# Six wide gate pieces of an MoE layer's unrouted tiles are computed between the two routed halves

### Which function is being tuned?

```python
x = x + _layernorm(_attn(_layernorm(x)))        # gated linear recurrence
x = x + _layernorm(_ffn(_layernorm(x)))
# _ffn: T = 4096 tokens, H = 128, E = 32 experts, I = 96, K = 4
scores = jax.nn.sigmoid(x @ gate_w.T)
_, topk_ids = jax.lax.top_k(scores + e_bias[None, :], K)
topk_w = jnp.take_along_axis(scores, topk_ids, axis=1)
topk_w = topk_w / jnp.sum(topk_w, axis=1, keepdims=True)
combine = jnp.zeros((T, E), jnp.float32).at[jnp.arange(T)[:, None], topk_ids].add(topk_w)
g = jnp.einsum('th,ehi->tei', x, w1)
u = jnp.einsum('th,ehi->tei', x, w3)
a = jax.nn.silu(g) * u * combine[:, :, None]
out = jnp.einsum('tei,eih->th', a, w2)
```

### Which lines change?

For the first six wide pieces, TensorE makes both gates, ScalarE the silu and VectorE the product of silu and second gate in a block that each engine runs after its last slot of half 0 and before its first of half 1. The products are kept in six parts of the second half's buffer for gathered rows. In the last stage VectorE multiplies them by the shares in place, TensorE adds their outputs behind the gates of pieces 6 and 7, and the loop runs over the other 42 pieces. The work on gathered rows is tied to other piece numbers, and part of it follows the loop.

```diff
 
+        EARLY = 6
+        early = [yk[1][:, TH[1] - 5:, :, :].rearrange("p j k c -> p (j k c)")[:, e * WIDE[0]:(e + 1) * WIDE[0]] for e in range(EARLY)]
+
         w2p = xn2_all[:, 0:PIECES, :]
         accT = [gx[:, 0:WIDE[0]], hn[:, 0:WIDE[1] // P, :].rearrange("p j c -> p (j c)")]
         acc = [hT[:, 0:WIDE[0]].rearrange("p (j c) -> p j c", c=C), hn[:, WIDE[1] // P:2 * WIDE[1] // P, :]]
...
 
+            def gate_piece(e):
+
+                i, here = place(e)
+                act.wait_ge(d_gu, 2 * e + 1 + e // PIECES)
+                ge(act, d_act, free_for(e))
+                act.activation(silu_e[i][:, here], gates_of(e)[0], ACT.Silu).then_inc(d_silu, 1)
+
             def slot(h, t, i, on):
 
...
                     slot(h, most[h] * BODY + 3 * BODY + t, t, stages(left=t))
+                if h == 0:
+                    for e in range(EARLY):
+                        gate_piece(e)
...
 
-                if e < TH[0]:
-                    weighted(e // GT, e % GT)
-                if 15 <= e < 19:
-                    weighted(GH, e - 15)
-                if e == 19:
+                if EARLY <= e < EARLY + TH[0]:
+                    weighted((e - EARLY) // GT, (e - EARLY) % GT)
+                if 19 <= e < 23:
...
+                    weighted(5, (e - 31) // 2)
+                if e == 42:
                     root_last(1)
                     root_last(2)
-                if 40 <= e < 44:
-                    norm_last(4 + (e - 40) // 2, 1, e % 2)
-                if e in (44, 45):
-                    weighted(6, e - 44)
+                if 44 <= e < 48:
+                    norm_last(4 + (e - 44) // 2, 1, e % 2)
 
             def turned_back(n):
 
                 act.wait_ge(d_y, PIECES * (n + 1))
                 act.copy(accT[n], ps_out[n]).then_inc(d_turn, 1)
 
-            for e in range(HALVES * PIECES):
-                i, here = place(e)
-                act.wait_ge(d_gu, 2 * e + 1 + e // PIECES)
-                ge(act, d_act, free_for(e))
-                act.activation(silu_e[i][:, here], gates_of(e)[0], ACT.Silu).then_inc(d_silu, 1)
+            for e in range(EARLY, HALVES * PIECES):
+                gate_piece(e)
                 between(e)
             act.preload_act_table(ACT.Sqrt)
+            for j in range(by_act(6)):
+                weighted(6, j)
             turned_back(1)
             for j in range(by_act(7)):
...
 
+            def early_piece(e):
+
+                i, here = place(e)
+                dve.wait_ge(d_silu, e + 1)
+                dve.wait_ge(d_gu, 2 * e + 2)
+                dve.tensor_tensor(early[e], silu_e[i][:, here], gates_of(e)[1], ALU.mult).then_inc(d_act, 1)
+
             for h in range(HALVES):
                 if h:
                     for n in range(10, 16):
@@ -1320,6 +1337,9 @@
                         slot(h, q * BODY + BODY + i, q + (i + 1) // BODY, i, stages())
                 for t in range(3):
                     slot(h, most[h] * BODY + 3 * BODY + t, most[h] + 2, t, stages(left=t))
+                if h == 0:
+                    for e in range(EARLY):
+                        early_piece(e)
 
             def sums(g, n):
...
 
-                if 4 <= e < 16:
-                    sums(e // 4 - 1, e % 4)
-                if e in (14, 15):
-                    sums(3, 2 * e - 28)
-                    sums(3, 2 * e - 27)
-                if e == 20:
+                if EARLY + 4 <= e < EARLY + 16:
+                    sums((e - EARLY) // 4 - 1, (e - EARLY) % 4)
+                if e in (20, 21):
+                    sums(3, 2 * e - 40)
+                    sums(3, 2 * e - 39)
+                if e == 24:
...
-                if e == 42:
+                if e == 45:
                     add_d(0)
-                if 42 <= e < 46:
-                    weigh_in_6(e - 42)
-                if e == 45:
-                    add_last(4)
-                if e == 46:
-                    add_last(5)
-                if e == 47:
-                    two_sums(6, by_act(6))
+                if 45 <= e < 48:
+                    weigh_in_6(e - 45)
 
             done = 3 * (G - 2)
...
@@ -1443,19 +1457,26 @@
                 dve.scalar_tensor_tensor(out=rows[:, 0:n, 0, :], in0=rows[:, 0:n, 0, :], scalar=1.0, in1=rows[:, 0:n, 1, :],
                                          op0=ALU.mult, op1=ALU.add).then_inc(c_sum, 1)
 
-            dve.wait_ge(v_share, 11)
-            for e in range(HALVES * PIECES):
+            for e in range(EARLY):
+
+                dve.wait_ge(d_share, e // 3 + 1)
+                dve.tensor_tensor(early[e], early[e], share_place(e), ALU.mult).then_inc(d_in, 1)
+            for e in range(EARLY, HALVES * PIECES):
 
                 i, here = place(e)
                 dve.wait_ge(d_silu, e + 1)
-                if e == 0:
-                    dve.wait_ge(d_gu, 2)
+                if e == EARLY:
+                    dve.wait_ge(d_share, EARLY // 3 + 1)
                 dve.tensor_tensor(in_e[i][:, here], silu_e[i][:, here], share_place(e), ALU.mult).then_inc(d_in, 1)
                 dve.wait_ge(d_in, e + 1)
                 dve.wait_ge(d_gu, 2 * e + 2)
-                ge(dve, d_y, free_for(e))
+                ge(dve, d_y, free_for(e) if e > EARLY + 1 else 0)
                 dve.tensor_tensor(act_e[i][:, here], in_e[i][:, here], gates_of(e)[1], ALU.mult).then_inc(d_act, 1)
                 between(e)
+            weigh_in_6(3)
+            add_last(4)
+            add_last(5)
+            two_sums(6, by_act(6))
             done += 2 * K
             dve.wait_ge(c_sum, done + 1)
...
             most = [steps_value(pe, 0)]
+
+            w1s, w3s = (w13[:, n, :, :].rearrange("c e i -> c (e i)") for n in range(2))
+
+            def piece_at(e):
+                q, m = e % PIECES // 3, e % 3
+                return slice(q * QUAD * I + m, (q + 1) * QUAD * I, I // PART), PASS[e // PIECES]
+
+            def early_gates(e):
+
+                at, tokens = piece_at(e)
+                ge(pe, d_act, free_for(e))
+                pe.matmul(gates_of(e)[0], w1s[:, at], xd[:, tokens], start=True, stop=True).then_inc(d_gu, 1)
+                pe.matmul(gates_of(e)[1], w3s[:, at], xd[:, tokens], start=True, stop=True).then_inc(d_gu, 1)
 
             def expert(i, b):
                 return pe.snap(experts[i % BODY][b], min_val=0, max_val=E - 1)
@@ -1766,6 +1800,10 @@
                 for t in range(FIXED[h]):
                     if h == 0 and t == 20:
                         most.append(steps_value(pe, 1))
+                    if h and t < 2:
+                        pe.wait_ge(d_silu, EARLY - 1 + t)
+                    if h and 0 < t < 3:
+                        pe.wait_ge(d_act, EARLY - 2 + t)
                     if h and t == 3:
                         wait_apart(pe, b_yc[0], most[0] * BODY + 3 * BODY)
                     slot(h, t, t // BODY, t % BODY, stages(t))
@@ -1774,34 +1812,34 @@
                         slot(h, q * BODY + BODY + i, q + 1, i, stages())
                 for t in range(BODY):
                     slot(h, most[h] * BODY + 3 * BODY + t, most[h] + 3, t, stages(left=t))
-
-            pe.wait_ge(s_w2p, 16 * QUAD)
+                if h == 0:
+                    for e in range(EARLY):
+                        early_gates(e)
+
             pe.wait_ge(v_share, 11)
-            w1s, w3s = (w13[:, n, :, :].rearrange("c e i -> c (e i)") for n in range(2))
 
             def shares_of(q):
                 n, q_in = divmod(q, E // QUAD)
-                pe.matmul(share_place(3 * q), owners[:, q_in * QUAD:(q_in + 1) * QUAD, :].rearrange("p e b -> p (e b)"),
+                return pe.matmul(share_place(3 * q), owners[:, q_in * QUAD:(q_in + 1) * QUAD, :].rearrange("p e b -> p (e b)"),
                           thirds[:, PASS[n]], start=True, stop=True)
 
             def gate_pieces(e):
-                n, q, m = e // PIECES, e % PIECES // 3, e % 3
-                at = slice(q * QUAD * I + m, (q + 1) * QUAD * I, I // PART)
+                at, tokens = piece_at(e)
                 ge(pe, d_act, free_for(e))
-                pe.matmul(gates_of(e)[0], w1s[:, at], xd[:, PASS[n]], start=True, stop=True).then_inc(d_gu, 1)
-                if e == 0:
-                    shares_of(0)
-                if m == 1 and e < PIECES:
+                pe.matmul(gates_of(e)[0], w1s[:, at], xd[:, tokens], start=True, stop=True).then_inc(d_gu, 1)
+                if e % 3 == 1 and e < PIECES:
+                    ge(pe, d_in, EARLY if e < EARLY + 3 else 0)
                     shares_of(e // 3 + 1)
-                pe.matmul(gates_of(e)[1], w3s[:, at], xd[:, PASS[n]], start=True, stop=True).then_inc(d_gu, 1)
+                pe.matmul(gates_of(e)[1], w3s[:, at], xd[:, tokens], start=True, stop=True).then_inc(d_gu, 1)
 
             def out_piece(e):
                 n, piece = divmod(e, PIECES)
                 i, here = place(e)
-                pe.wait_ge(d_act, e + 1)
```

(102 more changed lines are left out.)

### Where does the old version spend its time?

One profiled execution on the slowest core, in us unless ns is written; L12 is line 12 of the kernel. 1 busy time (PEld: TensorE's weight loads), 2 busy tenths in 40 slices (PEclk: granted clock), 3 DMA queues, 4 the chain that ended last, 5 costly groups with the idle time before them and its releaser, 6 DMA issues.

```text
span 339.9 us, 6533 instructions
## 1 busy us (share of the span) xinstructions
PE 273.1 (80%) x1489; PEld 218.5 (64%) x1490; DVE 251.8 (74%) x952; ACT 215.5 (63%) x562; POOL 235.2 (69%) x273
## 2 busy tenths in 40 slices
PE   4665575674464989999978999999999999999950
PEld 2233243452343878898867989888776776899720
DVE  3789687787976578795465979744569987977796
ACT  6939779888815545555533556555588678865752
POOL 4397777767777777777745777777777777777500
PEclk9976789876755999999995999999999999999985
DMA  4999999961113456677645999886511211422222
GB/s 111 326 306 286 278 281 277 302 173 47 48 49 115 134 168 198 200 210 211 188 141 162 228 263 282 224 217 179 151 49 46 53 49 46 128 76 54 68 66 63
DMA packets 83999, 54.81 MB, mean 161 GB/s; under 512 B 8032, under 2 KB 80512, under 8 KB 83968
## 3 DMA queue, kind: packets, MB, share of 16 engines
q1 hardware_dynamic: 57472, 30.85, 33.4%
q0 software_dynamic: 6912, 14.17, 14.7%
q10 hardware_dynamic: 19584, 9.44, 9.7%
HBM read 25.07 MB, written 29.36 MB: 160 GB/s over the span
## 4 chain that ended last, share of the span: by engine, by line
PE 43%; POOL 22%; DVE 11%; issue 10%; ACT 8%; DMA 4%; SPq 1%; POOLq 0%; ACTq 0%; DVEq 0%
POOL xs_dram L433 22%; PE bank L1793 7%; PE bank L1804 7%; PE bank L1798 7%; PE bank L1724 7%; PE bank L1760 4%; PE bank L1719 3%; DMA xb<-xs_dram 2%; PE bank L1741 2%; PE bank L1568 2%; DVE st L786 1%; DVE hT L946 1%; DMA wi_raw<-in_L_attn_Wi_dram 1%; ACT ti_tr L505 1%; PE bank L1561 1%
## 5 line engine op out<-in xcount | busy, mean ns | idle before, releaser
L442 POOL DMA_INDIRECT yk<-ys_dram,row_ys x108 | 106.6, 987 | 39.0 <-issue 26.7
L433 POOL DMA_INDIRECT xs_dram<-xn_all,row_xs x108 | 108.1, 1001 | 35.9 <-issue 32.3
L1724 PE MATMUL bank<-w,xbT 128*128 x288 | 61.6, 338 | 0.0
L681 ACT COPY xbT<-bank 128x256 f32<-128x256 f32 x72 | 26.9, 373 | 37.0 <-PE bank L1719 35.6
L1192 DVE TENSOR_TENSOR act_a<-silu,bank 128x192 f32<-128x192 f32 x72 | 25.3, 351 | 31.2 <-ACT silu L684 29.0
L1724 PEld LDWEIGHTS bank<-w,xbT 128*128 128x128 f32 x288 | 47.1, 197 | 0.2
L1760 PE MATMUL bank<-w2s,aT 96*128 x288 | 45.6, 281 | 0.1
L1719 PE MATMUL bank<-ident,xb 128*128 128x128 f32 x144 | 30.5, 289 | 10.6 <-DMA xb<-xs_dram 10.5
L1760 PEld LDWEIGHTS bank<-w2s,aT 96*128 96x128 f32 x288 | 37.7, 191 | 1.9 <-issue 1.4
L1804 PE MATMUL bank<-at_at,xn_all 128*128 128x384 f32 (+1 forms) x96 | 34.9, 446 | 3.4 <-DVE at_at L1457 3.3
L684 ACT ACTIVATE silu<-bank 128x192 f32<-128x192 f32 x72 | 23.9, 332 | 20.2 <-PE bank L1724 19.2
(11 more groups left out here) (225 smaller groups left out, 509.1 us busy)
## 6 DMA issues: line engine op xcount, KB each, us to landing
xb<-xs_dram SPq DMA_DIRECT2D x144, 64.0 KB
ys_dram<-yb ACTq DMA_DIRECT2D x72, 128.0 KB
xs_dram<-zeros SPq DMA_DIRECT2D x2, 2048.0 KB, 10.3
ys_dram<-zeros SPq DMA_DIRECT2D x1, 2816.0 KB, 13.7
ys_dram<-zeros SPq DMA_DIRECT2D x1, 2560.0 KB
x_sb<-in_L_attn_x_dram SPq DMA_DIRECT2D x8, 256.0 KB, 5.2
xs_dram<-xn_all,row_xs POOLq DMA_INDIRECT x108
yk<-ys_dram,row_ys POOLq DMA_INDIRECT x108, 2.5
```

The lines of the kernel that those rows point to most:

```text
L433: pool.indirect_dma_start(out=xs[h], out_offset=bass.IndirectOffsetOnAxis(ap=row_xs[:, j, k:k + 1], axis=0), in_=xn2_all[:, j, :], in_offs ...
L442: pool.indirect_dma_start(out=yk[h][:, j - h * TP, k, :], out_offset=None, in_=ys[h], in_offset=bass.IndirectOffsetOnAxis(ap=row_ys[:, j, ...
L681: act.copy(xbT[:, p, :, :].rearrange("c b t -> c (b t)"), ps_xbT[p][:, 0:2 * P]).then_inc(b_xc[h], 1)
L1724: ins = pe.matmul(ps_gu[o][:, b * 2 * I:(b + 1) * 2 * I].rearrange("t (w a i) -> t w a i", w=2, a=1), xbT[:, o, b, :], w13[:, :, bass.ds(e ...
```

### How fast was the old version?

| | before |
|---|---|
| device time, median of 3 (lowest to highest) | 343.05 us (342.06 to 344.37) |
| profiled execution, its own time | 341.64 us |
| its span | 339.9 us |
| TensorE busy, share of the span | 273.1 us, 80% |
| VectorE | 251.8 us, 74% |
| ScalarE | 215.5 us, 63% |
| GpSimd | 235.2 us, 69% |
| granted TensorE clock, mean | 0.898 |

### What was expected?

TensorE was taken to bound the last stage, VectorE the tail. A gain of 7.3 us less a delay of 4.0 gave 3.3 us net from 343.05: predicted 339.7 us, range 336.0 to 343.8.

### Did it help?

Faster: a run takes 0.6% less time than it did.

| | before | after |
|---|---|---|
| device time, median of 20 runs (lowest to highest) | 344.41 us (341.12 to 347.32) | 341.69 us (339.80 to 344.91) |
| ratio to before, 95% interval | | 0.994 (0.9915 to 0.9965) |
| span of the profiled execution | 339.9 us | 338.4 us |

A forecast was written before the change was run, and what follows sets the result against it.

The forecast's parts named there:

- What bounds the kernel there: Between the halves TensorE idles, then runs at half clock; in the last stage TensorE bounds, in the tail VectorE.
- The stage shorter by 7.3 us: Last stage: 12 gate passes of 0.65 us removed, 7.8 us, less 0.5 us for shares and products at its start.
- Delay of the second half by 4.0 us: Second half's slots: 2.8 us left from the block after the clock's gain, plus 1.2 us for VectorE.
- VectorE's backlog: Second half: VectorE runs six products, then the weights once done in the gap, and can't catch up; 1.2 us more delay.
- the block itself: Between the halves: gates run from 176.4 to about 184.2 us; 2.8 us of delay stay after the clock's 3.3.
- 3.3 us back from the clock: Second half's first slots: at full clock, slots that had started at 178.1 us catch up some 3.3 us.
- Gathers with about 2 us of room: Second half's gathers start up to 4 us later; over 9 us of room shrink to about 2, so they don't bind.
- The way to the other side: After the block, VectorE's backlog idles TensorE, the clock falls again, delay becomes 9 us, gathers are late: 345 us.
- The 9 us of delay: Second half's delay, instead of 4.0 us, if the clock falls again in the first slots behind VectorE's backlog.

### Why was the prediction right in kind and wrong in size?

The kernel became faster by 0.6% (ratio 0.994, 0.9915 to 0.9965; about 2.1 us); 1% was forecast. In the traces the end came 1.75 us earlier, counted from the end of the first half's slots. The main cause: moving the gates is an exchange. The last stage became 6.05 us shorter, and the second half's slots 4.29 us longer; those 4.29 us are what is left after the clock's fall in the gap is saved. Filling the gap of the kernel before with idle work shortened that leg by 1.5 us; by this estimate the exchange without the clock would give next to nothing (6.05 - 4.29 - 1.5 = 0.3 us).

- **What bounds the kernel there: right.** TensorE waited 1.66 us between the halves, then ran at 0.50 of its clock (1.2 GHz) from 178.5 to about 185.3 us; with the gates in the gap it ran at 1.00 (2.4 GHz). The Trainium skill, "TensorE: Matmul & The Clock Gate", Part 1, gives the same two states and lays them to how busy the engine has been; by that, the filled gap should keep the clock, and the trace agrees.
- **The stage shorter by 7.3 us: this step failed.** The forecast took 12 passes of 0.65 us, less 0.5 us, and carried them to the end. TensorE did finish its gates 8.4 us sooner, counted from the slots' end. But the sum that opens the tail came only 6.05 us sooner. VectorE's work in the stage fell by only 4.0 us (69.18 to 65.19), and weighings and adds that used to be done between pieces now stand behind the last product, 2.4 us of them. The forecast named the tail as VectorE's and yet priced it with TensorE's saving; it had no term for what the change puts behind the last product. With the sums and roots of one group tied to pieces two lower, VectorE's unbroken stretch began 2.7 us earlier and the sum came 1.2 us sooner, which the times (ratio 0.9935, beside 0.994) did not resolve. The operations behind the last product stayed there in that kernel, and no run put them back between the pieces, so how much of the 2.4 us a better placement would save is open.
- **ScalarE's table switch sits at the head of that stretch; the forecast had no term for it.** The roots moved from piece 38 to 42, so that the switch at 314.05 us comes only 1.8 us earlier, counted from the slots' end, than that at 311.26 before, and VectorE waits 2.1 us behind it (1.9 before). Two loads of 1.28 us each stand around the roots. The Trainium skill, "ScalarE: Activation LUTs", section "What ACT_TABLE_LOAD costs", gives about 1.28 us for a load and a drain of about 1.38 us beside it. The trace agrees on the load; no drain shows, as the roots start at 315.34, right behind the load.
- **Delay of the second half by 4.0 us: right in sum (4.29), its parts near.** VectorE's backlog was put at 1.2 us and the block itself at 2.8. With VectorE's weights threaded between the early products the kernel took 0.990 of the time before, and the second half 68.64 us in one profile and 69.50 in another (with later gathers), instead of 70.97. So the backlog is 1.5 to 2.3 us and the block 2.0 to 2.8 (68.64 or 69.50 less 66.68): the backlog was too small, and the block right or too large.
- **3.3 us back from the clock: too much.** The windows of the kernel before show about 6.8 us at half clock, and half of that is 3.4; but TensorE stood still in part of it (0.97 us in one wait). With the gap of the kernel before filled by 14 transposes of the identity, the first slots came 2.1 us earlier and the second half ended 1.5 us earlier; blocks that had not yet been loaded took the rest (a wait of 1.54 us). That kernel took 0.9946 (0.9918 to 0.9973) of the time before, as much as the whole change.
- **Gathers with about 2 us of room: right.** GpSimd now waits 4.71 us for the second half's stores (0.30 before), and its last gather starts 5.1 us later, where up to 4 were forecast. In two kernels with gathers later still, VectorE waited for rows only once they were 2.3 to 2.7 us later than in the changed kernel; the wait came at the first product on the last tile's rows, and not at the last product, which the forecast had looked at. In the changed kernel no operation of VectorE waits for a gathered row.
- **The way to the other side: seen, but rare and smaller.** In one of four profiles with the backlog, TensorE's wait of 1.91 us for VectorE was followed by about 3.4 us at 0.50 of the clock (190.7 to 194.1), and the second half took 72.50 us instead of 70.97 to 71.47. The 9 us of delay did not come (5.8 at most, 72.50 - 66.68). That kernel, whose gathers were also 3.0 us later, took 1.0003 of the time before. How the 2.2 us over the changed kernel divide over its runs was not settled.

In the traces the net is -6.05 + 4.29 = -1.76 us, where -7.3 + 4.0 = -3.3 was forecast: 1.25 us of the miss lie in the stage and 0.3 in the delay. Both terms come from the same two profiles, so that they add up is no check of them; the check is the times, with about 2.1 us.

### What carries over to other kernels?

Before work is moved into an idle gap, see what the other engines did in that gap: work that used to hide there comes behind the new block. Threading it between the block's steps brought the second half forward by 1.5 to 2.3 us here (0.990 against 0.994, with overlapping intervals), beside 1.75 us for the move itself. A saving on the engine that bounds a stage is cut short by what the next engine still has to do behind its last step: here 8.4 us became 6.05. And where the clock falls in a gap, fill the gap with idle work first: here that alone gave as much (0.9946) as the move (0.994).

### What did the runs show of the hardware?

The clock's fall could not be foretold from the length of a wait. Behind waits of 1.85, 1.89 and 1.93 us it stayed at 1.00, and behind one of 1.91 us it fell to 0.50. In the kernel before it had fallen at 178.5 us, behind a wait of 1.66 us and one transpose, 0.1 us into the next wait of 0.97 us, as its windows show (columns as in the earlier trace rows):

```profile
178.00:178.50 0.50, 0.33 (x1) 0.14 (x1) 0.46 (x3) 0.00 (x0) 0.00 (x0) 1.00 0.34 63
178.50:179.00 0.50, 0.00 (x0) 0.00 (x0) 0.43 (x2) 0.00 (x0) 0.00 (x0) 0.50 1.02 303
```

In the kernel with the filled gap, waits of 0.19, 0.98, 0.27 and 0.15 us in the first slots, and one of 1.54 us later, left it at 1.00.
